# A two-layer graph network on eight cores: the mask's subtraction goes to GpSimd, and seven more pieces of the adjacency are split

**Profiler page.** How to read it: one execution, slowest core, us unless ns; L and a number is a source line. 1 busy time by engine, 2 the same in 40 slices (tenths; PEclk the granted TensorE clock), 3 DMA queues, 4 the chain that set the end, 5 groups by cost and what they waited for, 6 DMA issues and landing times.

```text
span 334.4 us, 5105 instructions; the slowest of 8 cores (328.5 to 334.4 us)
## 1 busy us (share of the span) xinstructions
PE 301.5 (90%) x1269; PEld 156.2 (47%) x1269; DVE 265.5 (79%) x579; ACT 202.5 (61%) x360; POOL 0.8 (0%) x7
## 2 busy tenths in 40 slices
PE   0659999659899999999999999999999999999792
PEld 0224444334344555465545654555455644545661
DVE  3477998898888879897989698878988798766762
ACT  1134914734788568856786587666777588455450
POOL 0000000000000000000000000000000000000000
PEclk9979999987999999999999999999999999999978
DMA  5999799953299736994599539993999399700000
GB/s 130 302 351 343 248 287 334 308 194 105 95 273 310 298 127 218 318 324 146 179 294 326 208 110 328 306 280 145 317 336 319 126 300 326 257 1 0 3 1 35
DMA packets 10976, 74.49 MB, mean 223 GB/s; under 512 B 1472, under 2 KB 1472, under 8 KB 2240
## 3 DMA queue, kind: packets, MB, share of 16 engines
q1 hardware_dynamic: 10656, 74.13, 68.1%
q10 hardware_dynamic: 288, 0.00, 0.0%
HBM read 73.86 MB, written 0.26 MB: 222 GB/s over the span
## 4 chain that ended last, share of the span: by engine, by line
PE 69%; DMA 10%; DVE 9%; issue 5%; ACT 5%; DVEq 1%; SPq 0%; ACTq 0%
PE ps L894 14%; PE ps L916 11%; PE ps L910 9%; PE ps L912 9%; PE ps L911 9%; PE ps L1031 7%; DMA adj_ring<-adj_t 7%; DMA xs<-x_nodes 3%; PE ps L881 3%; DVE split_lo L621 2%; PE ps L1019 2%; PE ps L1025 1%; PE ps L1024 1%; PE ps L1026 1%; DVE stats L689 1%
## 5 line engine op out<-in xcount | busy, mean ns | idle before, releaser
L621 DVE SCALAR_TENSOR_TENSOR split_lo<-adj_ring,split_hi 128x1024 f16<-128x1024 f32 x94 | 112.7, 1221 | 16.5 <-ACT split_hi L397 11.6
L397 ACT ACTIVATE split_hi<-adj_ring 128x1024 f16<-128x1024 f32 x94 | 96.2, 1049 | 19.5 <-DMA adj_ring<-adj_t 18.8
L910 PE MATMUL ps<-split_hi,h_hi 128*128 128x512 f16 x188 | 72.1, 383 | 0.3 <-DVE split_lo L621 0.3
L911 PE MATMUL ps<-split_lo,h_hi 128*128 128x512 f16 x188 | 72.0, 383 | 0.0
L912 PE MATMUL ps<-split_hi,h_lo 128*128 128x512 f16 x188 | 72.0, 383 | 0.0
L894 PE MATMUL ps<-adj_ring,h_then_values_and_ones 128*128 128x512 f32 x104 | 47.4, 592 | 0.0
L894 PE MATMUL ps<-mask_ring,h_then_values_and_ones 128*128 128x512 f32 x32 | 17.8, 719 | 14.6 <-ACT h_then_values_and_ones L387 14.6
L912 PEld LDWEIGHTS ps<-split_hi,h_lo 128*128 128x128 f16 x188 | 18.5, 99 | 22.7 <-issue 0.8
L910 PEld LDWEIGHTS ps<-split_hi,h_hi 128*128 128x128 f16 x188 | 18.6, 99 | 22.2 <-issue 6.4
L911 PEld LDWEIGHTS ps<-split_lo,h_hi 128*128 128x128 f16 x188 | 18.6, 99 | 21.8 <-issue 5.5
L916 PE MATMUL ps<-msgT,wT 128*128 128x512 f32 x48 | 24.5, 598 | 3.5 <-ACT zT L427 3.2
(11 more groups left out here) (122 smaller groups left out, 349.8 us busy)
## 6 DMA issues: line engine op xcount, KB each, us to landing
adj_ring<-adj_t SPq DMA_DIRECT2D x60, 1024.0 KB, 8.3
mask_ring<-adj_t SPq DMA_DIRECT2D x8, 1024.0 KB, 12.6
xs<-x_nodes SPq DMA_DIRECT2D x2, 512.0 KB, 12.7
xs<-x_nodes SPq DMA_DIRECT2D x1, 768.0 KB, 16.4
wT<-weights_t SPq DMA_DIRECT2D x1, 448.0 KB, 9.1
xs<-x_nodes SPq DMA_DIRECT2D x1, 256.0 KB, 3.2
out_nodes<-own_max_in_two SPq DMA_DIRECT2D x1, 256.0 KB, 2.0
bias<-biases ACTq DMA_DIRECT2D x1, 3.5 KB, 3.4
```

The lines of the kernel that those rows point to most:

```text
L397: nc.scalar.activation(split_hi[:, splits(n) % SPLIT, :, :], piece(n), ACT.Copy, scale=A_SCALE).then_inc(s_hi, 1)
L621: nc.vector.scalar_tensor_tensor(out=split_lo[:, slot, :, :], in0=piece(n), scalar=A_SCALE, in1=split_hi[:, slot, :, :], op0=ALU.mult, op1 ...
L910: nc.tensor.matmul(AGG[c % 2], lhsT=h0_hi[:, j, :], rhs=hi, start=j == 0, stop=False)
L911: nc.tensor.matmul(AGG[c % 2], lhsT=h0_hi[:, j, :], rhs=lo, start=False, stop=False)
```

**Old kernel.**

- time, median of 3 runs: 337.44 us (336.62 to 337.82)
- the profiled execution's own time: 336.36 us
- its span, slowest core (core 3): 334.4 us
- spans of the 8 cores: 328.5 to 334.4 us
- PE busy: 301.5 us (90%)
- DVE busy: 265.5 us (79%)
- ACT busy: 202.5 us (61%)
- POOL busy: 0.8 us (0%), 7 instructions
- DMA: 74.49 MB, mean 223 GB/s
- PE busy from 100 to 140, 140 to 180, 180 to 220, 220 to 260, 260 to 300 us: 39.72, 40.00, 40.00, 39.72, 40.00 us
- DVE busy in the same stretches: 33.42, 34.61, 33.89, 33.23, 33.00 us
- PE and DVE busy from 60 to 100 us: 31.45 and 34.20 us

**Task.**

```python
h = relu(layernorm(x))                          # x: 4096 x 128
agg = adj @ h                                   # adj: 4096 x 4096, fp32
msg = relu(agg @ W_msg.T + b_msg)
x = x + gru_cell(msg, h, W_ih, W_hh, b_ih, b_hh)
h = relu(layernorm(x))
n = norm(h, axis=1)
cos = beta * (h @ h.T) / (n @ n.T + 1e-7)
P = softmax(cos + (1 - adj) * -1e9, axis=1)     # adj is not 0/1: entries from 0 to 1
x = x + P @ h
```

**Patch.** GpSimd subtracts the maximum from all eight mask loads, in their order, each as soon as the load is there, the maximum is ready and no piece still reads the raw values; VectorE waits for a new semaphore before it adds a mask. `WHOLE` goes from 2 to 1, so the piece at step 14 of chunks 1 to 7 is split and only the piece at step 15 stays whole. For all chunks but the first, the step "centred" (ScalarE subtracts the means) moves from 9 to 10. The last entry of `MASK_SLOT`, from which the last mask's load is placed, is `NPIECE - 2` instead of `NPIECE`.

```diff
-WHOLE, FIRST_WHOLE = 2, 4
+WHOLE, FIRST_WHOLE = 1, 4
...
-STEP = {
+FIRST_STEP = {
     "h turned": -3, "hT": -2, "sums taken": -3, "msg product": 2, "msgT": 1, "r, z and hn products": 3,
     "r, z and hn": 4, "reset part": 4, "in product": 4, "candidate's argument": 5, "candidate": 7, "kept part": 7,
     "gru turned": 8, "residual": 8, "centred": 9, "norms": 11, "invert": 11, "h1": 12, "keys turned": 14,
     "keys high": 12, "keys low": 12, "norms kept": 11,
 }
+STEP = {
+    "h turned": -3, "hT": -2, "sums taken": -3, "msg product": 2, "msgT": 1, "r, z and hn products": 3, "r, z and hn": 4, "reset part": 4, "in product": 4, "candidate's argument": 5, "candidate": 7, "kept part": 7, "gru turned": 8, "residual": 8, "centred": 10, "norms": 11, "invert": 11, "h1": 12, "keys turned": 14, "keys high": 12, "keys low": 12, "norms kept": 11,
 }
...
+def steps(g):
+
+    return FIRST_STEP if g == 0 else STEP
...
-    MASK_SLOT = [SLOT[R * g] - MASK_LEAD for g in range(NCH - 1)] + [NPIECE]
-    AT = {step: {NPC * (g + 1) + STEP[step]: g for g in range(NCH - 1)} for step in STEP}
+    MASK_SLOT = [SLOT[R * g] - MASK_LEAD for g in range(NCH - 1)] + [NPIECE - 2]
+    AT = {step: {NPC * (g + 1) + steps(g)[step]: g for g in range(NCH - 1)} for step in STEP}
...
     @block.gpsimd
...
+        def below_max(g):
+
+            pool.wait_ge(s_mring[g % MRING], 16 * (g // MRING + 1))
+            if g < MRING:
+                pool.wait_ge(s_agg, Q // H * (g + 1))
+            if g == 0:
+                pool.wait_ge(s_m, 1)
+            else:
+                pool.wait_ge(s_below, g)
+            nc.gpsimd.tensor_tensor(masks(g), masks(g), m_bc[:, :].unsqueeze(1).broadcast_to([P, Q, CH]),
+                                    ALU.subtract).then_inc(s_below, 1)
+
+        for g in range(NCH):
+            below_max(g)
...
     @block.vector
...
-        def below_max(g):
-            dve.wait_ge(s_mring[g % MRING], 16 * (g // MRING + 1))
-            if g < MRING:
-                dve.wait_ge(s_agg, Q // H * (g + 1))
-            if g == 0:
-                dve.wait_ge(s_m, 1)
-            link(nc.vector.tensor_tensor(masks(g), masks(g), m_bc[:, :].unsqueeze(1).broadcast_to([P, Q, CH]),
-                                         ALU.subtract))
-
         def add_mask(t):
             dve.wait_ge(s_log, t + 1)
+            dve.wait_ge(s_below, t // Q + 1)
...
-            for g in range(NCH):
-                if s == MASK_SLOT[g]:
-                    below_max(g)
```

More of the change, by code:

```diff
@@ L40 @@
     "keys high": 12, "keys low": 12, "norms kept": 11,
+}
+STEP = {
+    "h turned": -3, "hT": -2, "sums taken": -3, "msg product": 2, "msgT": 1, "r, z and hn products": 3, "r, z and hn": 4, "reset part": 4, "in product": 4, "candidate's argument": 5, "candidate": 7, "kept part": 7, "gru turned": 8, "residual": 8, "centred": 10, "norms": 11, "invert": 11, "h1": 12, "keys turned": 14, "keys high": 12, "keys low": 12, "norms kept": 11,
 }
@@ L61, in tile_slots @@
     for t in range(TAIL):
-        s = max(s + SPACING, NPC * (t // R + 1) + STEP["keys turned"] + LAG)
+        s = max(s + SPACING, NPC * (t // R + 1) + steps(t // R)["keys turned"] + LAG)
         slots.append(s)
@@ L187, in build_program @@
     s_mxt = sem("own_max_over_tiles_ready")
+    s_below = sem("mask_below_max")
     s_mps = sem("own_max_turned")
```

**After the run.** The edit cost 10.0% of the run time.

The changed kernel took 370.38 us (median of 10 runs, 369.13 to 388.28) against 336.78 us before (median of 10, 335.06 to 339.05): ratio 1.0999, 95% interval 1.0966 to 1.1032. It is 10% slower, 33.6 us. In some executions of any of these kernels all cores of one die show a lower clock and the time is some per cent longer; the 388.28 us here is one, two of four runs (371.33 and 380.34 us) of the second experiment are others, and the ratios are made without them.

What follows compares the result with a forecast made beforehand. TensorE was taken as the bound from 180 to 220 us. 337.4 - 3.0 (split pieces) + 4.0 (waits for h1 values) + 3.5 (exclusion by GpSimd) = 341.9 us; predicted 341.5 us, range 334.3 to 350.

Steps and rivals of the forecast that it cites:

- TensorE bounds the middle: From 180 to 220 us TensorE is busy in all 40 us and bounds the kernel where most of the change acts.
- trading a whole piece for a split one: On TensorE, a 1.72 us whole product becomes six matmuls of about 1.30; seven chunks save 3.0 us.
- The inversion of the norms is pushed back: Step 14's split delays VectorE's inversion about 0.5 us; TensorE waits about 0.7 us in six chunks, 4 us in all.
- 1.0 us net: TensorE's 4.0 us of added waits for h1 values, set against 3.0 us saved by split pieces.
- the first four subtractions cost 3.5 us or more: From 86.1 us, under exclusion, GpSimd's first four hold VectorE's splits at least 9.2 us; 3.5 us or more remains uncovered.
- 3.2 us of lead: Part of the splits' hold taken as covered: a split ended at 186.74 us and was used at 189.98.
- 2.3 us of work taken off: Part of the splits' hold by the first four subtractions taken as covered by work removed.
- The later four fall near the same tight chain: GpSimd's last four subtractions would land near the chain from norms' inversion to h1 values; no size given.
- the engines run side by side: Strongest opposing case: VectorE and GpSimd overlap, delayed inversion is absorbed, all 3.0 us kept, 334.4 us; chance of faster 0.38.
- the case with exclusion: GpSimd's subtraction and VectorE's splits, both reading two SBUF operands, shut each other out: 3.5 us added, sum 341.9 us.

Runs made afterwards that it cites:

- the second experiment: The changed kernel with the subtraction back on VectorE at its old step, the earlier last mask kept: 342.95 and 343.42 us in two runs.

**Why the prediction had the right direction and a size far too small.**

The main cause of the 33.6 us: GpSimd's subtraction reads two operands from SBUF, and while it runs, about 4.8 us, VectorE's instructions with two SBUF operands stand still; those are the splits that TensorE's next piece needs and the GRU's last steps. With nothing but the subtraction moved to GpSimd the kernel took 370.31 us, as long as with the full change (370.38). With everything but the move it took about 343.2, with the last four subtractions on GpSimd as well 355.3, and with all eight 370.38: in this order the splits and steps cost 6.3 us, the last four 12.1 and the first four 15.1. With GpSimd writing the same tiles and reading nothing, for longer, the splits kept their 1.22 us, and with the reading subtraction one took 5.51. The Trainium skill states this ("SBUF — State Buffer", "Who interferes with whom"): a VectorE instruction with two SBUF inputs contends with a GpSimd instruction that reads SBUF, not with one that only writes it, and whoever comes second fully blocks. The traces agree, with 5.51 us against 1.22. It goes both ways: the two subtractions that began while a held VectorE instruction was just ending took 4.76 and 5.30 us, the two that didn't 4.51.

- *TensorE bounds the middle, and trading a whole piece for a split one saves 0.43 us a chunk.* Right as a price, but it wasn't kept. With everything but the move the kernel took 342.95 and 343.42 us against 336.91.
- *The inversion of the norms is pushed back and TensorE waits 0.7 us a chunk for the h1 values, 4 us in all.* Right in mechanism: in the kernel without GpSimd's part an ordinary chunk waits 0.40 to 0.60 us, in the full change 0.54 to 0.94 us. It missed two chunks, of 1.38 and 2.53 us, in which the chain had started late. In these chunks ScalarE had waited 3.39 and 4.34 us for a load, and with the slack gone such a wait probably reached TensorE. It also counted six chunks and left out the first, for which the same chain ends in the own nodes' queries: TensorE waited 3.06 us for them, on the same core before 1.43. Behind this wait and the one of 2.53 us the granted clock was at its lower level for 3.4 us each. The forecast for this part was 1.0 us net; it measured about 6.
- *If the engines shut each other out, the first four subtractions cost 3.5 us or more.* This is the step that failed, by its size. It priced a subtraction at VectorE's 2.29 us, the lower bound, and then used the bound as the cost; GpSimd takes 4.5 to 5.6 us, and 19.5 us for the four. The prediction's own sum with that time, less 3.2 us of lead and 2.3 us of work taken off, gives 14.0 us. It read 86.1 us, where VectorE came to its first subtraction, as the time from which the four were free to run; GpSimd began at 76.58 us, as soon as the maximum was spread, so the first one held the step mean_neg on the way to the norms (2.53 us instead of 0.17). The other three left VectorE room for three instructions with two SBUF operands, and TensorE stood idle for 11.28 us. And it left out what follows an idle TensorE: from 92 to 107 us the granted clock was 0.50, the 1.2 GHz level, where it had been 1.00 before the change. The chunk ended 16.6 us late.
- *The later four fall near the same tight chain.* Said, but given no price in the sum: the second step that failed. The mask loads land while VectorE works towards the GRU's last step. A hold of 4.3 us there makes TensorE wait 3.7 to 3.9 us, and the clock at 0.76 to 0.79 in the 7 to 8 us behind it costs about 1.7 more. Three times that is 16.4 us in the trace of the full change. With only these four on GpSimd the kernel took 355.3 us, 12.1 more than the 343.2 with none there, and its three waits were 3.23, 3.75 and 3.17 us.
- *On the other side, 334.4 us if the engines run side by side.* They don't. But this case is not what made the forecast small. The forecast of 341.5 us is nearly the 341.9 us that the prediction summed for exclusion, so it was the case with exclusion that was priced too low. With 14.0 us for the first four in place of 3.5, the same sum gives 352.4 us, above the upper end of 350 before the later four are counted.

What stays open: of the first 16.6 us, TensorE's waits make up 14.6 (11.28, 3.19 and 1.80 us, against 0.99 and 0.65 before), but what the low clock by itself costs there isn't isolated. Nor is it isolated why the 6 us of the splits and steps don't show on top of the move in the slowest core's time. Two readings bear on it: averaged over the spans of all 8 cores the full change took 363.6 us and the move alone 361.8, so a part of it does show there; and in two of the last three chunks, where TensorE is held 3.7 to 3.8 us for the GRU's last step, no wait for h1 of 0.2 us or more follows.

**What to carry to other kernels.**

GpSimd isn't a free engine beside a busy VectorE. Before moving work there, list what VectorE does in the same stretch: where it has two SBUF operands, or is a TENSOR_SCALAR, and GpSimd reads, price the move as GpSimd's full duration added to VectorE's order, at whatever point the data happens to land, and not as VectorE's time taken off. When a rival mechanism has a large price, work that price out to the end, with the other engine's own duration, the wait and then the clock after the wait; a lower bound is not a price; and where a chain has only some tenths of a microsecond of slack, an added instruction ahead of it also turns occasional late loads into waits.

**What the runs showed of the hardware that was not expected.**

- A write-only GpSimd instruction also holds VectorE, but others: where GpSimd wrote zeros and read nothing, TENSOR_SCALAR on 128x4 or 128x8 values, 0.17 us before, took 1.1 to 1.8 us beside 1.8 us fills, while split_lo (1.22) and h_lo (0.69) ran on. The reading subtraction held it too: mean_neg (128x4) took 2.53 us. The Trainium skill ("SBUF — State Buffer", "Who interferes with whom") says that tensor_scalar can enter a mode that uses both ports; these rows agree, down to instructions of four values a partition.
- BATCH_NORM_STATS2 kept its length beside the reading subtraction (four in 0.87 us, as before the change), and so did an instruction with one operand in SBUF and one in PSUM (0.68 us wholly beside it).
- The same GpSimd subtraction took from 4.51 to 5.61 us over the 8 cores, so its own time isn't fixed beside a busy VectorE.
- The granted clock was at half for about 3.4 us (7 us at a mean of 0.76) after each wait of 3.7 us: the fp16 matmuls from 240.22 to 243.21 us are recorded with 0.63 us, and with 0.38 us again after that.
